# A GpSimd clear behind every four indirect transfers, and a deeper scatter pass, in a four-layer graph network

## The chip, the cores and the metric

One Trainium2 chip, one of its cores. The metric is the device time of one execution of the whole program in microseconds (us), the median of several runs. PE is TensorE's matmul side and PEld its weight loads, DVE is VectorE, ACT is ScalarE, POOL is GpSimd, SP is SyncE. POOLq, DVEq and so on are the instruction queues (sequencers) of these engines.

## The reference, cut to what matters

3125 nodes with 128 features, 100000 edges sorted by destination, four residual layers, each on the layer-normed and rectified nodes h:

```python
h = relu(layernorm(x))
x = x + L0(h)      # feature @ W; msgs = w_edge * xw[dst]; segment_sum(msgs, src); batch norm; relu; + feature
h = relu(layernorm(x))
x = x + L1(h)      # hw = einsum('ni,rio->nro', h, W); segment_sum(hw[src, rel], dst)
h = relu(layernorm(x))
x = x + L2(h)      # attention of 8 heads from x[src] and x[dst]; softmax by dst; segment_sum(x_src * alpha, dst)
h = relu(layernorm(x))
x = x + L3(h)      # Q[dst] * K[src] + edge bias; softmax by dst; segment_sum(p * V[src], dst) @ Wo + bo
```

## The kernel before, in words

**Tiles and quads.** The edges, sorted by destination, lie in tiles of 128 (one edge to a partition), each tile inside one block of 128 nodes. There are `T` = 816 tiles with padding, of which `T_FULL` = 808 can hold edges. Four tiles are a quad; `NQ` = 204 and `NQ_FULL` = 202 quads. A row of 128 indices moves with one indirect DMA of GpSimd, so each pass over the edges has 808 of these.

**Four passes.** (0a) The *scatter pass*: for each quad DVE makes four one-hot matrices of the destinations (L1055), PE turns them (L958) and ACT copies them out of PSUM (L733), PE multiplies them with the node products and so fetches the row of each edge (L968), DVE weights the rows (L1470) and copies the source number beside them (L1472), and GpSimd scatters them to the DRAM table `msgs` (L591), sorted by source. Messages wait in `msg_ring`, twelve quads long; before DVE writes a ring slot again it waits for the transfers that emptied it (`quad_out`). Up to `DEEP` = 4 one-hot quads and 4 turned quads are under way. After all transfers SP reads `msgs` back in half-groups and PE adds them up by source (L979). (1) The *relation pass*: GpSimd gathers rows of `rel_table` into `row_ring` (L607), PE adds them up with one-hots of DVE (L1587, seven quads ahead). (2) and (3) are the *attention pass* and the *transformer pass*: GpSimd gathers rows of `gat_table` and `kv_table` (both L623), and PE and DVE run a longer chain on them (turn L793, fetch L801, clear and sums L808 and L818, scores L1605 or L1630, weights L1188, sums into `acc` L1166).

**What orders GpSimd.** Its program is a plain list: a wait at the head of each quad, then four indirect DMAs. In the scatter pass the wait is on `quad_rdy` (DVE has written the quad); in the three gather passes there is none for the first twelve quads, and then one on `agg` (PE has used the ring slot). All engines are unrolled there, so no loop costs stand in between. Between passes are layer norms, node products and table writes, in which GpSimd waits.

Of the kernel before, what the change touches and what calls it, by code (L numbers as in the profile page):

```python
# [22 lines left out]
P = 128  # L23
N = 3125
F = 128
# [42 lines left out]
DEEP = 4  # L68
ENDS = 6
# [12 lines left out]
assert SPAN * 2 * F + QUAD * F + 2 * QUAD * HEADS <= T * REC and ROUNDS * SPAN == T and RING % 2 == RING % AHEAD == 0  # L82
# [3 lines left out]
def gnn(nc, a, out):  # L86
    ctx = ExitStack()
    with ctx:
        def sb(name, shape, dt=F32):
            return ctx.enter_context(nc.sbuf_tensor(name, shape, dt))  # L90

        def sem(name):
            return ctx.enter_context(nc.semaphore(name))
# [67 lines left out]
        bn = sb("bn", [P, 4, F])  # L161
        tile_sel = sb("tile_sel", [P, BODY])
# [27 lines left out]
        onehot_q = onehot[:, 0:2, :, :].rearrange("p a (b q) c -> p (a b) q c", q=QUAD)  # L190
        oht0 = SPAN * MSG + AHEAD * HALF
        onehot_tq = work[:, oht0:oht0 + DEEP * QUAD * P].rearrange("p (r q c) -> p r q c", q=QUAD, c=P)
# [76 lines left out]
        def rep(ap, n):  # L269
            return ap.rearrange("p (o k) -> p o k", o=1).to_broadcast([ap.shape[0], n, ap.shape[1]])  # L270

        def blocks_of(engine, row, first, n, top=NB):
# [81 lines left out]
        src_sub = sem("src_sub")  # L354
        centred = sem("centred")
# [23 lines left out]
        at_quad = {"0a": 0, "2": NQ, "3": NQ + NQ_FULL}  # L379
        at_got = at_quad  # L380
        n_deep = NQ + DEEP - 1
        at_oh = {"0a": 0, "0b": n_deep, "1": n_deep + NH_FULL, "2": n_deep + NH_FULL + NQ_FULL,
                 "3": n_deep + NH_FULL + 2 * NQ_FULL}
        at_turn = {"0a": 0, "2": NQ + 2, "3": NQ + 2 + NQ_FULL}
        at_oht = {"0a": 0, "2": NQ, "3": NQ + NQ_FULL}
# [130 lines left out]
        def _(pool):  # L516
# [70 lines left out]
            pool.wait_ge(gap_out, 16 * NB)  # L587
            for q in range(NQ_FULL):
                pool.wait_ge(quad_rdy, q + 1)
                for t in range(QUAD * q, QUAD * (q + 1)):  # L590
                    nc.gpsimd.indirect_dma_start(  # L591
                        msgs, bass.IndirectOffsetOnAxis(ap=idx_a[:, t:t + 1], axis=0),
                        msg_ring[:, t % SPAN, :], None, bounds_check=PLACES - 1, oob_is_err=False)\
                        .then_inc(quad_out[q % QUADS], 16)
            for k in range(QUADS):
                pool.wait_ge(quad_out[k], 16 * QUAD * quad_turns[k])
            pool.wait_ge(quad_rdy, NQ)
# [5 lines left out]
            for q in range(NQ_FULL):  # L603
                if q >= QUADS:
                    pool.wait_ge(agg, at_agg["1"] + QUAD * (q + 1) - SPAN)
                for t in range(QUAD * q, QUAD * (q + 1)):
                    nc.gpsimd.indirect_dma_start(  # L607
                        row_ring[:, t % SPAN, :], None, rel_table,
                        bass.IndirectOffsetOnAxis(ap=idx_b[:, t:t + 1], axis=0)).then_inc(quad_in[q % QUADS], 16)

            for n, table, ring in ((2, gat_table, gat_ring), (3, kv_table, kv_ring)):
                if n == 2:
                    pool.wait_ge(links_set, 1)
                else:
                    pool.wait_ge(acc_used, 1)
                nc.gpsimd.memset(acc[:, :, :], 0.0).then_inc(added, 2 * HALF)
                for i in range(2):
                    pool.wait_ge(tab_out[i], 16 * tab_at[n][i])
                for q in range(NQ_FULL):
                    if q >= QUADS:  # L620
                        pool.wait_ge(agg, at_agg[f"{n}"] + QUAD * (q + 1) - SPAN)
                    for t in range(QUAD * q, QUAD * (q + 1)):
                        nc.gpsimd.indirect_dma_start(  # L623
                            ring[:, t % SPAN, :], None, table,
                            bass.IndirectOffsetOnAxis(ap=idx_a[:, t:t + 1], axis=0)).then_inc(quad_in[q % QUADS], 16)


        @block.scalar
        def _(act):
# [99 lines left out]
            for g in range(BODIES):  # L729
                for k in range(DEEP):  # L730

                    act.wait_ge(tr_done, g * DEEP + (k + 1))
                    nc.scalar.activation(onehot_tq[:, k, :, :], ps_turn[k], ACT.Copy).then_inc(oht_rdy, 1)  # L733
# [32 lines left out]
        def _(pe):  # L766
# [187 lines left out]
            def turn(q, k):  # L954

                pe.wait_ge(oh_rdy, q + 1)
                for j in range(QUAD):
                    ins = nc.tensor.transpose(ps_turn[k % DEEP][:, j, :], onehot_q[:, k % DEEP, j, :], ident)  # L958
                ins.then_inc(tr_done, 1)
            turn(0, 0)  # L960
            turn(1, 1)
            for g in range(BODIES):
                regs = blocks_of(ENG.PE, 0, g * BODY, BODY)
                for k in range(DEEP):
                    turn(g * DEEP + (k + 2), k + 2)
                    pe.wait_ge(oht_rdy, g * DEEP + (k + 1))
                    for j in range(QUAD):
                        ins = nc.tensor.matmul(ps_got[k][:, j, :], onehot_tq[:, k, j, :],  # L968
                                               nodes[:, bass.ds(regs[QUAD * k + j], 1), :], start=True, stop=True)
                    ins.then_inc(got, 1)  # L970
            pe.wait_ge(quad_rdy, NQ)
# [70 lines left out]
        def _(dve):  # L1042
# [4 lines left out]

            def one_hots(first, k):

                V.tensor_tensor(onehot[:, k % 2, 0:QUAD, :], rep(iota[:, :], QUAD),  # L1050
                                bc(dst_local[:, bass.ds(first, QUAD)], P), ALU.is_equal).then_inc(oh_rdy, 1)

            def one_hots_deep(first, k):

                V.tensor_tensor(onehot_q[:, k % DEEP, :, :], rep(iota[:, :], QUAD),  # L1055
                                bc(dst_local[:, bass.ds(first, QUAD)], P), ALU.is_equal).then_inc(oh_rdy, 1)
# [404 lines left out]
            for k in range(DEEP - 1):  # L1461
                one_hots_deep(4 * k, k)

            def messages(g):
                for k in range(QUADS):
                    wait_if(dve, tr_done, g * QUADS + k)
                    one_hots_deep(g * SPAN + 4 * (k + DEEP - 1), k + DEEP - 1)
                    dve.wait_ge(got, g * QUADS + (k + 1))
                    wait_if(dve, quad_out[k], g * (16 * QUAD))
                    V.tensor_tensor(msg_ring[:, 4 * k:4 * k + 4, 0:F], ps_got[k % DEEP],  # L1470
                                    bc(weight[:, bass.ds(g * SPAN + 4 * k, QUAD)], F), ALU.mult)
                    V.tensor_copy(msg_ring[:, 4 * k:4 * k + 4, F], src_f[:, bass.ds(g * SPAN + 4 * k, QUAD)])\  # L1472
                        .then_inc(quad_rdy, 1)
            messages(0)
            for g in range(1, ROUNDS):
                messages(g)
# [188 lines left out]
```

## Time and profile before

| | us |
|---|---|
| median of 3 runs | 5040.42 (5033.31 to 5055.93) |
| the profiled execution | 5041.59 |
| its span in the trace | 5039.7 |

The profiled execution is 1.9 us longer than its span, and 1.2 us above the median. By stage, the span divides so (the boundaries are the first and the last transfer of each pass; the transfers are POOL's):

| stage | from to, us | length | POOL busy |
|---|---|---|---|
| sorting, node products, tile map | 0 to 286 | 286 | 55.5 |
| scatter pass | 286 to 1328 | 1042 | 795.0 |
| sums by source, batch norm, relation table | 1328 to 1624 | 296 | 0.1 |
| relation pass | 1624 to 2722 | 1098 | 851.9 |
| layer norm, attention table | 2722 to 2770 | 48 | 2.6 |
| attention pass | 2770 to 3811 | 1041 | 794.0 |
| layer norm, transformer tables | 3811 to 3901 | 90 | 3.0 |
| transformer pass | 3901 to 4967 | 1066 | 819.6 |
| output | 4967 to 5040 | 73 | 0.0 |

The busy time of an indirect DMA on POOL is the time in which the cores of GpSimd write its descriptors, not the time in which the data moves. "Idle before" in a row is the time since the end of the instruction before it on the same engine; "issue" as its releaser means that the profile shows nothing that the engine waited for.

### The profile page before, as it was taken

The page shows a single profiled execution, that of the slowest core. Times are in us where ns is not written, and L with a number is a line of the kernel's source. Part 1 is how long each engine was busy: PE and PEld are TensorE (multiplying, and loading weights), DVE is VectorE, ACT ScalarE, POOL GpSimd, SP SyncE. Part 2 cuts the span into 40 slices and gives each one's busy share as a digit, 9 for nine tenths or more (in the row PEclk, how much of TensorE's full clock was granted, in tenths as well). Part 3 has the DMA queues.
Part 4 walks back from the last instruction along what each step waited for, and adds up shares of the span by engine and source line. Part 5 has one row for each costly group of instructions (what it writes and reads, how often), then busy time and mean ns, then how long its engine had stood idle before and what let it go on. Part 6 is the DMA issues. An engine that isn't in the chain of part 4 may idle for free.

```text
span 5039.7 us, 57422 instructions
## 1 busy us (share of the span) xinstructions
PE 3105.5 (62%) x17749; PEld 2657.5 (53%) x17749; DVE 2527.0 (50%) x5806; ACT 546.4 (11%) x1135; POOL 3321.7 (66%) x3283
## 2 busy tenths in 40 slices
PE   5754454544495444333334788888886677777776
PEld 5643444443493333333333677777774565555665
DVE  7842222222374111211112566666666788888886
ACT  2211111111002000000000111111111111111111
POOL 1357777777400777777774777777772777777773
PEclk7577556567798555555555677777777899999987
DMA  4411111111482111111111222222221333333332
GB/s 107 161 37 52 51 50 51 50 49 49 157 294 109 49 49 49 46 49 49 49 49 46 54 55 55 55 56 55 55 56 43 101 101 100 101 101 100 101 100 57
DMA packets 162114, 377.33 MB, mean 75 GB/s; under 512 B 59963, under 2 KB 72132, under 8 KB 160892
## 3 DMA queue, kind: packets, MB, share of 16 engines
q0 software_dynamic: 118656, 276.72, 20.4%
q1 hardware_dynamic: 38706, 94.06, 5.2%
q8 instruction: 165, 2.70, 0.2%
q10 hardware_dynamic: 4474, 2.92, 0.2%
q14 instruction: 113, 0.93, 0.1%
HBM read 292.49 MB, written 83.61 MB: 75 GB/s over the span
## 4 chain that ended last, share of the span: by engine, by line
POOL 58%; issue 19%; PE 10%; DVE 7%; DMA 3%; DVEq 2%; POOLq 0%; ACT 0%; ACTq 0%; SPq 0%
POOL work L623 26%; POOL work L607 17%; POOL msgs L591 15%; PE banks L979 4%; PE banks L782 2%; DVEq L1046 1%; PE banks L818 1%; DMA work<-kv_table,idx_a 1%; PE banks L801 1%; DVE work L1633 1%; DVE work L1630 1%; DVE acc L1166 1%; DVE arena L1341 1%; PE banks L808 1%; DVE work L1188 0%
## 5 line engine op out<-in xcount | busy, mean ns | idle before, releaser
L607 POOL DMA_INDIRECT work<-rel_table,idx_b x808 | 851.5, 1054 | 542.9 <-DMA rel_table<-work 296.8
L623 POOL DMA_INDIRECT work<-kv_table,idx_a x808 | 819.6, 1014 | 297.6 <-issue 238.7
L591 POOL DMA_INDIRECT msgs<-work,idx_a x808 | 795.0, 984 | 290.7 <-issue 244.5
L623 POOL DMA_INDIRECT work<-gat_table,idx_a x808 | 794.0, 983 | 291.5 <-issue 245.4
L1027 PE MATMUL banks<-work,arena 128*128 128x128 f32 x1616 | 413.7, 437 | 673.7 <-DMA work<-rel_table,idx_b 673.7
L1027 PEld LDWEIGHTS banks<-work,arena 128*128 128x128 f32 x1616 | 355.7, 324 | 737.8 <-issue 737.8
L818 PE MATMUL banks<-work,arena 128*128 128x136 f32 x3232 | 575.1, 332 | 61.2 <-DVE work L1188 58.2
L1587 DVE TENSOR_TENSOR arena<-iota,dst_local 128x512 f32<-128x512 f32 x202 | 139.7, 694 | 900.8 <-PE banks L1027 900.8
L818 PEld LDWEIGHTS banks<-work,arena 128*128 128x128 f32 x3232 | 512.7, 233 | 134.0 <-issue 124.4
L958 PE MATMUL banks<-ident_w,arena 128*128 128x128 f32 x824 | 196.0, 382 | 517.1 <-DVE arena L1055 516.3
L1470 DVE TENSOR_TENSOR work<-banks,arena 128x512 f32<-128x512 f32 x204 | 141.1, 692 | 720.0 <-DMA msgs<-work,idx_a 714.3
L958 PEld LDWEIGHTS banks<-ident_w,arena 128*128 128x128 f32 x824 | 126.6, 190 | 570.0 <-DVE arena L1055 555.4
L680 ACT ACTIVATE attr<-banks 128x512 f32<-128x512 f32 x404 | 241.3, 597 | 1441.7 <-PE banks L793 1437.6
L808 PE MATMUL banks<-nil 128*128 128x272 bf16 x1616 | 374.9, 319 | 29.1 <-DVE acc L1166 20.7
L1088 DVE TENSOR_TENSOR arena<-iota,dst_local 128x512 f32<-128x512 f32 x404 | 275.9, 684 | 118.6 <-PE banks L808 116.2
L968 PE MATMUL banks<-nodes,work 128*128 x1632 | 332.8, 372 | 0.0
L1166 DVE TENSOR_TENSOR acc<-acc,banks 128x544 f32 x404 | 287.0, 710 | 66.5 <-issue 37.0
L968 PEld LDWEIGHTS banks<-nodes,work 128*128 128x128 f32 x1632 | 313.5, 285 | 0.0
L793 PE MATMUL banks<-ident_w,arena 128*128 128x128 f32 x1616 | 307.0, 322 | 3.3 <-DVE arena L1088 3.3
L801 PE MATMUL banks<-nodes,attr 128*128 x1616 | 258.6, 312 | 46.4 <-ACT attr L680 33.4
L1188 DVE TENSOR_TENSOR work<-work 128x512 f32<-128x512 f32 x404 | 276.7, 685 | 0.2 <-issue 0.2
L801 PEld LDWEIGHTS banks<-s_dst,attr 128*128 128x128 f32 x1616 | 255.6, 240 | 28.0 <-issue 27.3
(297 smaller groups left out, 4261.5 us busy)
## 6 DMA issues: line engine op xcount, KB each, us to landing
work<-msgs SPq DMA_DIRECT2D x101, 516.0 KB, 4.6
msgs<-work,idx_a POOLq DMA_INDIRECT x808, 2.3
work<-rel_table,idx_b POOLq DMA_INDIRECT x808, 2.6
work<-gat_table,idx_a POOLq DMA_INDIRECT x808, 2.6
work<-kv_table,idx_a POOLq DMA_INDIRECT x808, 2.8
rel_table<-work SPq DMA_DIRECT2D x25, 512.0 KB, 2.6
attr<-in_edge_attr SPq DMA_DIRECT2D x50, 250.0 KB
rec<-work SPq DMA_DIRECT2D x1, 6400.0 KB, 18.5
```

Source lines behind the costliest of these rows:

```text
L591: nc.gpsimd.indirect_dma_start(msgs, bass.IndirectOffsetOnAxis(ap=idx_a[:, t:t + 1], axis=0), msg_ring[:, t % SPAN, :], None, bounds_check ...
L607: nc.gpsimd.indirect_dma_start(row_ring[:, t % SPAN, :], None, rel_table, bass.IndirectOffsetOnAxis(ap=idx_b[:, t:t + 1], axis=0)).then_in ...
L623: nc.gpsimd.indirect_dma_start(ring[:, t % SPAN, :], None, table, bass.IndirectOffsetOnAxis(ap=idx_a[:, t:t + 1], axis=0)).then_inc(quad_i ...
L793: ins = nc.tensor.transpose(psT[:, q % 2, j, :], span_oh[:, q % QUADS, j, :], ident)
L801: ins = nc.tensor.matmul(psG[:, q % 2, j, 0:width], oht_ring[:, q % 2, j, :], rows(blocks[j]), start=True, stop=True)
L808: ins = nc.tensor.matmul(psA[:, 4 + 2 * h:6 + 2 * h, 0:F + HEADS], nil[:, 0:P], nil.rearrange("p (a w) -> p a w", a=2), start=first, stop= ...
L818: nc.tensor.matmul(quad_sums[:, bass.ds(places[j], 1), :], span_oh[:, q % QUADS, j, :], sum_rows(QUAD * (q % QUADS) + j), start=False, sto ...
L958: ins = nc.tensor.transpose(ps_turn[k % DEEP][:, j, :], onehot_q[:, k % DEEP, j, :], ident)
L968: ins = nc.tensor.matmul(ps_got[k][:, j, :], onehot_tq[:, k, j, :], nodes[:, bass.ds(regs[QUAD * k + j], 1), :], start=True, stop=True)
L1027: ins = nc.tensor.matmul(block_sums[:, bass.ds(blocks[QUAD * (q % QUAD) + j], 1), :], rel_oh[:, q % REL_BUFS, j, :], row_ring[:, (QUAD * q ...
L1166: V.tensor_tensor(at, at, quad_sums, ALU.add).then_inc(added, QUAD)
L1188: V.tensor_tensor(rows, rows, ex.rearrange("p s (h o) -> p s h o", o=1) .to_broadcast([P, QUAD, HEADS, HD]), ALU.mult).then_inc(wgt_rdy, 1)
```

## The change

**Behind each quad of transfers**, in all four passes, GpSimd clears `breath`, a new tile of 128 x 128 floats that nothing reads, and then waits until that clear is complete before it goes on to the next quad. That is 808 clears and 808 waits.

**The scatter pass** is written anew for DVE, PE and ACT. Up to `HOTS` = 8 one-hot quads and `TURNED` = 5 turned quads are under way, and both now lie in `work` behind the message ring (the one-hots lay in `arena` before). PE turns three quads ahead of the fetch instead of two. PE now waits explicitly for `oht_rdy` before it turns into a PSUM bank and for `quad_rdy` before it fetches into one, ACT for `got` before it overwrites a turned quad, and DVE for `tr_done` eight quads back instead of four. The pass runs over 202 quads instead of 204 on DVE, PE and ACT; the last two held no edges, and GpSimd did not send them. Their counts are taken out of the semaphore offsets of the later passes.

```diff
+HOTS = 8
+TURNED = 5
+TURN_AHEAD = 3
+        breath = sb("breath", [P, F])
-        onehot_q = onehot[:, 0:2, :, :].rearrange("p a (b q) c -> p (a b) q c", q=QUAD)
-        onehot_tq = work[:, oht0:oht0 + DEEP * QUAD * P].rearrange("p (r q c) -> p r q c", q=QUAD, c=P)
+        onehot_tq = work[:, oht0:oht0 + TURNED * QUAD * P].rearrange("p (r q c) -> p r q c", q=QUAD, c=P)
+        ohq0 = oht0 + TURNED * QUAD * P
+        onehot_q = work[:, ohq0:ohq0 + HOTS * QUAD * P].rearrange("p (r q c) -> p r q c", q=QUAD, c=P)
...
             pool.wait_ge(gap_out, 16 * NB)
+            def breathe(n):
+                nc.gpsimd.memset(breath[:], 0.0).then_inc(breathed, 1)
+                pool.wait_ge(breathed, n)
             for q in range(NQ_FULL):
                 pool.wait_ge(quad_rdy, q + 1)
...
+                breathe(q + 1)
             for k in range(QUADS):
                 pool.wait_ge(quad_out[k], 16 * QUAD * quad_turns[k])
-            pool.wait_ge(quad_rdy, NQ)
...
+                breathe(NQ_FULL + q + 1)
...
+                    breathe(n * NQ_FULL + q + 1)
...
-            for g in range(BODIES):
-                for k in range(DEEP):
-                    act.wait_ge(tr_done, g * DEEP + (k + 1))
-                    nc.scalar.activation(onehot_tq[:, k, :, :], ps_turn[k], ACT.Copy).then_inc(oht_rdy, 1)
+            for q in range(NQ_FULL):
+                act.wait_ge(tr_done, q + 1)
+                if q >= TURNED:
+                    act.wait_ge(got, q - TURNED + 1)
+                nc.scalar.activation(onehot_tq[:, q % TURNED, :, :], ps_turn[q % DEEP], ACT.Copy).then_inc(oht_rdy, 1)
...
-            turn(0, 0)
-            turn(1, 1)
-            for g in range(BODIES):
-                regs = blocks_of(ENG.PE, 0, g * BODY, BODY)
-                for k in range(DEEP):
-                    turn(g * DEEP + (k + 2), k + 2)
-                    pe.wait_ge(oht_rdy, g * DEEP + (k + 1))
...
+            for q in range(TURN_AHEAD):
+                turn(q)
+            for q in range(NQ_FULL):
+                if q % QUAD == 0:
+                    regs = blocks_of(ENG.PE, 0, q * QUAD, BODY)
+                if q + TURN_AHEAD < NQ_FULL:
+                    turn(q + TURN_AHEAD)
+                pe.wait_ge(oht_rdy, q + 1)
+                if q >= DEEP:
+                    pe.wait_ge(quad_rdy, q - DEEP + 1)
...
-            for k in range(DEEP - 1):
-                one_hots_deep(4 * k, k)
+            for q in range(HOTS - 1):
+                hot_deep(q)
+            for q in range(NQ_FULL):
+                if q + HOTS - 1 < NQ_FULL:
+                    hot_deep(q + HOTS - 1)
```

GpSimd at the start of the scatter pass, before (`DMA ... x3` are three transfers in a row; in brackets are the semaphores that an instruction waits for):

```order
52 L591 DMA msgs<-work,idx_a 104448x129 [waits quad_rdy,gap_out]
53 L591 DMA msgs<-work,idx_a 104448x129 x3
54 L591 DMA msgs<-work,idx_a 104448x129 [waits quad_rdy]
55 L591 DMA msgs<-work,idx_a 104448x129 x3
56 L591 DMA msgs<-work,idx_a 104448x129 [waits quad_rdy]
```

and after:

```order
52 L602 DMA msgs<-work,idx_a 104448x129 [waits quad_rdy,gap_out]
53 L602 DMA msgs<-work,idx_a 104448x129 x3
54 L596 MEMSET breath 128x128
55 L602 DMA msgs<-work,idx_a 104448x129 [waits quad_rdy,breathed]
56 L602 DMA msgs<-work,idx_a 104448x129 x3
57 L596 MEMSET breath 128x128
58 L602 DMA msgs<-work,idx_a 104448x129 [waits quad_rdy,breathed]
```

A clear now stands behind each four transfers, and the first transfer of the next quad waits for it. GpSimd at the start of the relation pass, after; before, 48 transfers stood there in a row without a wait:

```order
660 L596 MEMSET breath 128x128
661 L618 DMA work<-rel_table,idx_b 128x128 [waits breathed]
662 L618 DMA work<-rel_table,idx_b 128x128 x3
663 L596 MEMSET breath 128x128
664 L618 DMA work<-rel_table,idx_b 128x128 [waits breathed]
665 L618 DMA work<-rel_table,idx_b 128x128 x3
```

The rest of this pass and the two others read alike, with `agg` beside `breathed` from the thirteenth quad on. PE at the start of the scatter pass, before (L958 turns, L968 fetches, `oh_rdy` counts DVE's one-hot quads):

```order
255 L958 MATMUL banks<-ident_w,arena 128x128 [waits oh_rdy,h_out]
256 L958 MATMUL banks<-ident_w,arena 128x128 x3
257 L958 MATMUL banks<-ident_w,arena 128x128 [waits oh_rdy]
258 L958 MATMUL banks<-ident_w,arena 128x128 x3
259 L274 TENSOR_LOAD maps
260 L958 MATMUL banks<-ident_w,arena 128x128 [waits oh_rdy]
261 L958 MATMUL banks<-ident_w,arena 128x128 x3
262 L968 ISA [waits oht_rdy]
263 L968 MATMUL banks<-nodes,work 128x128
```

and after:

```order
257 L973 MATMUL banks<-ident_w,work 128x128 [waits oh_rdy]
258 L973 MATMUL banks<-ident_w,work 128x128 x3
259 L973 MATMUL banks<-ident_w,work 128x128 [waits oh_rdy]
260 L973 MATMUL banks<-ident_w,work 128x128 x3
261 L279 TENSOR_LOAD maps
262 L973 MATMUL banks<-ident_w,work 128x128 [waits oh_rdy]
263 L973 MATMUL banks<-ident_w,work 128x128 x3
264 L986 ISA [waits oht_rdy]
265 L986 MATMUL banks<-nodes,work 128x128
```

One more quad is turned ahead of the first fetch. On DVE eight one-hot quads stand in a row there instead of four, ahead of the first weighting.

## Rows read from the trace of the kernel before

**Rows 1.** The page: share of the chain of waits by engine and line

```profile
POOL 58%; issue 19%; PE 10%; DVE 7%; DMA 3%; DVEq 2%; POOLq 0%; ACT 0%; ACTq 0%; SPq 0%
```

**Rows 2.** Groups of instructions: count, busy us, mean ns, idle before and releasers

```profile
L607 POOL DMA_INDIRECT work<-rel_table,idx_b x808 | 851.5, 1054 | 542.9 <-DMA rel_table<-work 296.8
L623 POOL DMA_INDIRECT work<-kv_table,idx_a x808 | 819.6, 1014 | 297.6 <-issue 238.7
L591 POOL DMA_INDIRECT msgs<-work,idx_a x808 | 795.0, 984 | 290.7 <-issue 244.5
L623 POOL DMA_INDIRECT work<-gat_table,idx_a x808 | 794.0, 983 | 291.5 <-issue 245.4
L1470 DVE TENSOR_TENSOR work<-banks,arena 128x512 f32<-128x512 f32 x204 | 141.1, 692 | 720.0 <-DMA msgs<-work,idx_a 714.3
```

**Rows 3.** One line each: transfers' duration, ns min/median/max

```profile
L591 POOL DMA_INDIRECT msgs<-work,idx_a x808: 972/974/1477, 286.1 to 1326.2; - x162
L607 POOL DMA_INDIRECT work<-rel_table,idx_b x808: 941/947/6559, 1623.9 to 2720.5; - x162
L623 POOL DMA_INDIRECT work<-gat_table,idx_a x808: 941/947/2198, 2769.9 to 3809.1; - x162
L623 POOL DMA_INDIRECT work<-kv_table,idx_a x808: 942/949/1917, 3901.2 to 4965.8; - x162
```

**Rows 4.** POOL in order of time: start us, duration us, instruction, idle before it

```profile
0.97 0.20 POOL L518 MEMSET lower<- 128x128 f32 x1
...
2.50 0.31 POOL L524 TENSOR_SCALAR_AFFINE_SELECT ident_w<-ident_w 128x144 f32<-128x144 f32 x1 [0.16 <-POOL acc L522]
...
2720.53 0.94 POOL L607 DMA_INDIRECT work<-rel_table,idx_b  x1 [0.30 <-issue]
2721.46 3.07 POOL L616 MEMSET acc<- 128x3536 f32 x1
```

**Rows 5.** The same view, DVE and POOL: transfers that waited for DVE

```profile
123.85 0.18 DVE L1319 TENSOR_SCALAR gap_i<-gap 128x25 int32<-128x25 f32 x1
124.96 2.46 POOL L551 DMA_INDIRECT msgs<-bn,gap_i  x1 [64.70 <-DVE gap_i L1319]
...
285.09 0.17 DVE L1472 COPY work<-arena 128x4 f32<-128x4 f32 x1
286.12 1.03 POOL L591 DMA_INDIRECT msgs<-work,idx_a  x1 [44.64 <-DVE work L1472]
```

**Rows 6.** The chain of waits before the attention pass: start us, us, what

```profile
2765.40 3.79 DMA gat_table<-work
...
2769.94 0.95 POOL work L623
```

**Rows 7.** POOL in order of time: a plain DMA behind a clear

```profile
50.78 7.44 POOL L542 MEMSET work<- 128x8800 f32 x1 [46.86 <-PE banks L773]
58.17 2.08 POOL L546 DMA_DIRECT2D msgs<-bn  x1
```

**Rows 8.** DVE and POOL in order of time, in the relation pass

```profile
1704.06 0.69 DVE L1587 TENSOR_TENSOR arena<-iota,dst_local 128x512 f32<-128x512 f32 x1 [4.41 <-PE banks L1027]
1704.18 1.39 POOL L607 DMA_INDIRECT work<-rel_table,idx_b  x1 [0.30 <-issue]
1705.87 0.94 POOL L607 DMA_INDIRECT work<-rel_table,idx_b  x1 [0.30 <-issue]
```

**Rows 9.** Attention pass: busy us of each engine, granted clock, DMA share, GB/s

```profile
2770.00:3811.00 1041.00, 884.67 (x5217) 759.53 (x5216) 666.88 (x1967) 144.27 (x299) 793.98 (x808) 0.74 0.25 55
```

**Rows 10.** In order of time, where the scatter pass starts

```profile
279.11 2.49 DVE L1055 TENSOR_TENSOR arena<-iota,dst_local 128x512 f32<-128x512 f32 x4
...
284.24 1.06 PE L958 MATMUL banks<-ident_w,arena 128*128 128x128 f32 x4
...
284.48 0.69 DVE L1470 TENSOR_TENSOR work<-banks,arena 128x512 f32<-128x512 f32 x1 [2.88 <-PE banks L968]
```

More of the change, by code:

```diff
@@ L81 @@
 assert EP * EC == E and EC % (2 * ATT * ATT_BUFS) == 0 and NB % 2 == 1 and T * REC * 4 <= 56 * 1024
-assert SPAN * 2 * F + QUAD * F + 2 * QUAD * HEADS <= T * REC and ROUNDS * SPAN == T and RING % 2 == RING % AHEAD == 0
+assert SPAN * 2 * F + QUAD * F + 2 * QUAD * HEADS <= T * REC and SPAN * (F + 1) + AHEAD * HALF + (TURNED + HOTS) * QUAD * F <= T * REC and ROUNDS * SPAN == T and RING % 2 == RING % AHEAD == 0
 assert BODY * HEADS == P and CHUNKS == 3
@@ L354, in gnn @@
         src_sub = sem("src_sub")
+        breathed = sem("breathed")
         centred = sem("centred")
@@ L378, in gnn @@
         at_added = {"2": 2 * HALF, "3": T_FULL + 4 * HALF}
-        at_quad = {"0a": 0, "2": NQ, "3": NQ + NQ_FULL}
+        at_quad = {"0a": 0, "2": NQ_FULL, "3": 2 * NQ_FULL}
         at_got = at_quad
[L381 to L385, printed above, removed]
+        at_oh = {"0a": 0, "0b": NQ_FULL, "1": NQ_FULL + NH_FULL, "2": 2 * NQ_FULL + NH_FULL,
+                 "3": 3 * NQ_FULL + NH_FULL}
+        at_turn = at_quad
+        at_oht = at_quad
         quad_turns = [len(range(k, NQ_FULL, QUADS)) for k in range(QUADS)]
@@ L953, in _, with turn @@
             pe.wait_ge(h_out, NB)
-            def turn(q, k):
+            def turn(q):
                 pe.wait_ge(oh_rdy, q + 1)
+                if q >= DEEP:
+                    pe.wait_ge(oht_rdy, q - DEEP + 1)
                 for j in range(QUAD):
-                    ins = nc.tensor.transpose(ps_turn[k % DEEP][:, j, :], onehot_q[:, k % DEEP, j, :], ident)
+                    ins = nc.tensor.transpose(ps_turn[q % DEEP][:, j, :], onehot_q[:, q % HOTS, j, :], ident)
                 ins.then_inc(tr_done, 1)
-            turn(0, 0)
-            turn(1, 1)
-            for g in range(BODIES):
-                regs = blocks_of(ENG.PE, 0, g * BODY, BODY)
-                for k in range(DEEP):
-                    turn(g * DEEP + (k + 2), k + 2)
-                    pe.wait_ge(oht_rdy, g * DEEP + (k + 1))
[L967 to L971, printed above, removed]
+            for q in range(TURN_AHEAD):
[6 more added lines that the diff above has]
+                pe.wait_ge(oht_rdy, q + 1)
+                if q >= DEEP:
+                    pe.wait_ge(quad_rdy, q - DEEP + 1)
+                for j in range(QUAD):
+                    ins = nc.tensor.matmul(ps_got[q % DEEP][:, j, :], onehot_tq[:, q % TURNED, j, :],
+                                           nodes[:, bass.ds(regs[QUAD * (q % QUAD) + j], 1), :], start=True, stop=True)
+                ins.then_inc(got, 1)
+            pe.wait_ge(quad_rdy, NQ_FULL)
             zero_blocks(True)
@@ L1046, in drain @@
                 dve.drain()
[L1048 to L1056, printed above, removed]
             def layernorm(n):
@@ L1459, in _, with hot_deep @@
             V.tensor_scalar(idx_a[:, 0:T], fields[:, 0, :], float(PLACES), None, ALU.add).then_inc(tiles_set, 1)
-            for k in range(DEEP - 1):
-                one_hots_deep(4 * k, k)
[L1464 to L1476, printed above, removed]
+            def hot_deep(q):
+                if q >= HOTS:
+                    dve.wait_ge(tr_done, q - HOTS + 1)
+                V.tensor_tensor(onehot_q[:, q % HOTS, :, :], rep(iota[:, :], QUAD),
+                                bc(dst_local[:, QUAD * q:QUAD * q + QUAD], P), ALU.is_equal).then_inc(oh_rdy, 1)
+            for q in range(HOTS - 1):
[3 more added lines that the diff above has]
+                    hot_deep(q + HOTS - 1)
+                k = QUAD * (q % QUADS)
+                dve.wait_ge(got, q + 1)
+                if q >= QUADS:
+                    dve.wait_ge(quad_out[q % QUADS], 16 * QUAD * (q // QUADS))
+                V.tensor_tensor(msg_ring[:, k:k + QUAD, 0:F], ps_got[q % DEEP],
+                                bc(weight[:, QUAD * q:QUAD * q + QUAD], F), ALU.mult)
+                V.tensor_copy(msg_ring[:, k:k + QUAD, F], src_f[:, QUAD * q:QUAD * q + QUAD]).then_inc(quad_rdy, 1)
             dve.wait_ge(tr_done, at_turn["2"])
```

## The prediction

> **What bounds the kernel now.** I read the chain of waits first: POOL holds 58% of the span and "issue" 19% [rows 1]. The costliest groups say what that is: the indirect transfers of the four passes, 808 in each, with some 245 us of "issue" idle before each group, which is 0.30 us for each transfer [rows 2]. A transfer takes 0.974 us (median) in the scatter pass and 0.947 to 0.949 in the gather passes [rows 3]; with the 0.30 it comes to 1.25 to 1.28 us, a quad to 5.0 or 5.1, and 202 quads to the 1041 to 1098 us that a pass lasts. Nothing else is due in the passes: GpSimd waits for no other engine to speak of, and in the scatter pass DVE's weighting sat idle for 714 us waiting for transfers to empty the ring of twelve quads [rows 2]. So every us put on GpSimd's list within a pass is a us of the result, and what is made faster on DVE, PE or ACT in the scatter pass is worth nothing.
>
> A second thing to see is that the mean of a transfer is above its median [rows 2, 3]. The excess is 808 times 0.107 = 86 us in the relation pass, 53 in the transformer pass, 29 in the attention pass and 8 in the scatter pass, 176 us in all. Where it comes from: the transfer that starts beside DVE's one-hots takes 1.39 us, its neighbour 0.94 [rows 8]. In the relation pass nearly every quad has one such.
>
> **The deeper scatter pass.** Its cover is the full ring: DVE is twelve quads ahead of GpSimd, whether four or eight one-hot quads are under way. The two quads that go held no edges, and GpSimd never sent them. The start pays a little: PE turns one more quad before its first fetch, 1.06 us, and DVE makes four more one-hot quads, 2.49 us, which fit into its 2.88 us of idle time before the first weighting [rows 10]. I take +1 us, bounds 0 and 3. If the cover were gone, that is if GpSimd's quad became shorter than the chain of DVE, PE and ACT that fills the ring, depth would begin to matter; but GpSimd's quad gets longer here.
>
> **The clears.** A clear of 128 x 128 floats takes 0.20 us, and one queued behind a transfer starts at its end, without the 0.30 [rows 4]. So the 808 clears alone are 0.20 each, 162 us.
>
> **The waits** are the larger part. Today GpSimd's queue holds the next transfers while the cores still work on this one, and only 0.30 us shows between them. The wait for `breathed` empties that queue after each quad: the first transfer of the next quad, and the three behind it, can't be taken up before the clear is complete. I read three of the transfers that were released while GpSimd stood still. DVE's L1472 ended at 285.26 and the transfer started at 286.12, 0.86 us later; L1319 ended at 124.03 and its transfer started at 124.96, 0.93 later [rows 5]; the write of `gat_table` landed at 2769.19 and the gather started at 2769.94, 0.75 later [rows 6]. I take 0.86 for the scatter pass, since it is the same instruction, and 0.75 for the gathers, for the same reason. The other three of a quad follow at 0.30 as now.
>
> So the gap from a quad's last transfer to the next quad's first goes from 0.30 to 0.20 + 0.86 = 1.06 in the scatter pass, +0.76, and to 0.20 + 0.75 = 0.95 in the gathers, +0.65. The last clear of a pass is hidden by the landing of the last transfers, so 201 count in each pass: 201 x 0.76 = 153 us and 3 x 201 x 0.65 = 392 us, together 545.
>
> Bounds for the clear with its wait: above, 0.93 instead of 0.75 or 0.86, which is 0.20 + 0.93 - 0.30 = 0.83 a quad, 667 us. Below, only the semaphore's own way is exposed: GpSimd started L524 0.16 us after its own L522 had ended [rows 4]. If the transfer were already prepared and only its 0.30 came behind that, a quad would pay 0.20 + 0.16 = 0.36, 289 us. Lower still, the 0.30 may run beside the clear (rival three).
>
> The Trainium skill's page "DMA: Bandwidth & Descriptors", section "Anatomy of one DMA — SWDGE (gpsimd) path", gives about 50 ns for the sequencer's dispatch of such a DMA. By that, the wait would expose 0.16 + 0.05 + 0.30 and a quad would pay 0.41 instead of 0.65 or 0.76, some 330 us in all; the 0.75 to 0.93 us measured here [rows 5, 6] speak against it, and the sum goes by them.
>
> **The collisions with DVE.** They move, since DVE's one-hots are released by PE, and PE by the landing of a transfer. A quad gets longer while transfers fill 3.8 us of it as before, so a one-hot meets one a little less often. Bounds: all 176 us gone; or every one of the 606 gather quads pays 1.39 - 0.95 = 0.44 [rows 8], 267 us, which is 91 more than now. I take no change, as the pattern depends on a phase that I can't work out.
>
> **Sum.** 5041.6 (the profiled execution) + 545 + 1 = 5588, against its median 1.2 less: 5587. With the bounds: 5041.6 + 289 - 176 = 5155 at the lowest, 5041.6 + 667 + 3 + 91 = 5803 at the highest; the waits measured here [rows 5, 6] lie near the middle, and the forecast's own range is 5430 to 5760.
>
> **Rivals.** *One: the wait hides most of itself.* The instruction behind the wait is decoded ahead and held, so that only 0.16 us of the semaphore and the 0.30 show. For it: when many transfers are queued, a gap of 0.30 is all that shows. Against it: those that waited [rows 5, 6] had 45 to 65 us in which to be decoded ahead, and still took 0.75 to 0.93. It gives 289 us, 5330.
>
> *Two: PE becomes the bound.* A thinner stream of transfers lets TensorE's granted clock fall from the 0.74 of the attention pass towards 0.5, its 1.2 GHz level. PE is busy 885 of 1041 us there [rows 9]; if all of that grew with the clock, it would be 885 x 0.74 / 0.5 = 1309 us, against the 1041 + 131 = 1172 of the new pass. It would decide from a clock under 0.56, and cost up to 137 us more: 5650 to 5725. Against it: a busier PE was granted 2.4 GHz part of the time in this very pass.
>
> *Three, on the other side: the clear takes the place of the 0.30.* A DMA that follows a clear starts at 58.17, before the clear's end at 58.22 [rows 7]: its lead-in ran beside the clear. If this held here as well, the gap would stay near 0.30, the clears would be free, and the shifted phase could take all 176 us of collisions: 4866 us, and up to 5010 where part is left. It decides from less than 176 / 804 = 0.22 us added to a quad. Against it: that DMA did not wait for the clear in front of it, and these do.
>
> *Four: the edit does in sum nothing*, with a quad that pays 0.2 us and collisions that go: 5015 to 5065.
>
> **How the numbers follow.** The full exposure of the wait 0.61 (5430 to 5760), rival one 0.14 (5200 to 5430), rival two 0.05 (it ends within or just above the first), rival three 0.15, rival four 0.05. The predicted time is the first's, 5587. The range leaves out rivals three and four, 0.20: 5200 to 5760. Differences under 0.5% are about what a measurement of this kernel can't tell from none. Faster by more 0.15, within it 0.05, slower 0.80.
>
> **What would show it.** Right: the clear at about 0.20 us with no idle time before it; the first transfer of each quad idle for 0.75 to 0.9 us, on POOL's own clear, 800 times; the other three at 0.30; passes of about 1195 (scatter), 1230, 1172 and 1197 us; DVE in the scatter pass still waiting for transfers. Rival one shows 0.4 to 0.5 before the first transfer. Rival three shows 0.30 or less in all and a mean close to the median. Rival two shows POOL waiting for PE's L808 in the attention pass, at a clock near 0.5. What would prove all of this wrong is a transfer whose own duration differs from 0.95 once it follows a clear: no row of the trace has one.

## The result and the profile after

The changed kernel takes 5351.07 us, median of 8 runs (5345.76 to 5366.89), the kernel before 5038.78 us (5031.46 to 5055.93, 8 runs). The ratio is 1.0622, with a 95% interval of 1.0605 to 1.0639: the change made the kernel 312 us slower. The profiled execution has a span of 5342.6 us, 302.9 more than before.

The transfers' groups of the page (count, busy us, mean ns, idle before) correspond to those of [rows 2]:

```profile
L618 POOL DMA_INDIRECT work<-rel_table,idx_b x808 | 816.9, 1011 | 534.9 <-DMA rel_table<-work 295.6
L602 POOL DMA_INDIRECT msgs<-work,idx_a x808 | 843.4, 1044 | 394.2 <-issue 194.8
L635 POOL DMA_INDIRECT work<-kv_table,idx_a x808 | 831.1, 1029 | 290.3 <-issue 184.7
L635 POOL DMA_INDIRECT work<-gat_table,idx_a x808 | 809.9, 1002 | 284.5 <-issue 184.8
...
L1484 DVE TENSOR_TENSOR work<-banks,arena 128x512 f32<-128x512 f32 x202 | 139.7, 692 | 903.7 <-DMA msgs<-work,idx_a 902.6
```

The transfers' busy time went from 3260.1 to 3301.3 us in all (the first number behind the bar, added up over the four passes), 41 us more. The relation pass lost 35 of its 86 us of excess, the scatter pass gained 48, the transformer and the attention pass 12 and 16. The last two are no more than what varies anyway: with the same code and no clears, the attention pass of the kernel with the deeper scatter pass alone (below) has 809.3 us, 15 more than the kernel before. DVE's weighting in the scatter pass still waits for transfers, 903 us now.

POOL's waits say what the clears cost beside their own time (us in total, times, longest):

```profile
POOL msgs L602 <- POOL breath L596: 156.7, 201, 0.9
POOL work L635 <- POOL breath L596: 107.3, 396, 0.3
POOL work L618 <- POOL breath L596: 54.5, 201, 0.3
```

In the scatter pass the first transfer of a quad comes 0.78 us after the clear, in the relation pass 0.27. POOL and DVE in order of time in the scatter pass (start, duration, instruction, idle before it):

```profile
700.27 0.97 POOL L602 DMA_INDIRECT msgs<-work,idx_a  x1 [0.30 <-issue]
701.22 0.24 POOL L596 MEMSET breath<- 128x128 f32 x1
702.24 0.97 POOL L602 DMA_INDIRECT msgs<-work,idx_a  x1 [0.78 <-POOL breath L596]
...
703.44 0.69 DVE L1473 TENSOR_TENSOR work<-iota,dst_local 128x512 f32<-128x512 f32 x1
703.52 1.45 POOL L602 DMA_INDIRECT msgs<-work,idx_a  x1 [0.30 <-issue]
705.27 0.97 POOL L602 DMA_INDIRECT msgs<-work,idx_a  x1 [0.30 <-issue]
```

and POOL in the relation pass:

```profile
1904.71 1.25 POOL L618 DMA_INDIRECT work<-rel_table,idx_b  x1 [0.30 <-issue]
1905.96 0.22 POOL L596 MEMSET breath<- 128x128 f32 x1
1906.45 0.95 POOL L618 DMA_INDIRECT work<-rel_table,idx_b  x1 [0.27 <-POOL breath L596]
```

The gap between two quads, from the end of one's last transfer to the start of the next one's first, was 0.30 us. It is now 1.00 in the scatter pass (the clear starts 0.02 us ahead of the transfer's recorded end) and 0.22 + 0.27 = 0.49 in the gathers (the attention and the transformer pass read the same). So 201 x 0.70 = 140 us and 603 x 0.19 = 115 us, and 41 of the transfers themselves. One thing more stands in the trace: in every 18th quad of the scatter pass, ten times in all, the second transfer comes 1.33 us (once 1.39) behind the first instead of 0.30, which is 10 us. That makes 306 us for the four passes, and the stretches between them are 4 us shorter: 303, the growth of the span. The balance closes. Three things were open: why the same wait costs 0.78 in one pass and 0.27 in three, whether the new scatter pass has a part in its own 48 us of collisions, and what a collision is.

### The profile page after: what moved, and what is told of

Read it like the earlier page. It is cut to its first block and busy times, and to the rows that moved or that the text cites. A ratio compares the mean times of both kernels' runs of the same rounds, so it can differ in the third digit from the quotient of the medians.

```text
span 5342.6 us, 59510 instructions
## 1 busy us (share of the span) xinstructions
PE 3206.7 (60%) x17717; PEld 2733.4 (51%) x17717; DVE 2523.5 (47%) x5797; ACT 545.3 (10%) x1133; POOL 3543.5 (66%) x4091
## 5 line engine op out<-in xcount | busy, mean ns | idle before, releaser
L618 POOL DMA_INDIRECT work<-rel_table,idx_b x808 | 816.9, 1011 | 534.9 <-DMA rel_table<-work 295.6
L602 POOL DMA_INDIRECT msgs<-work,idx_a x808 | 843.4, 1044 | 394.2 <-issue 194.8
L635 POOL DMA_INDIRECT work<-gat_table,idx_a x808 | 809.9, 1002 | 284.5 <-issue 184.8
L986 PE MATMUL banks<-nodes,work 128*128 x1616 | 385.0, 414 | 607.9 <-DVE work L1486 607.9
L1045 PEld LDWEIGHTS banks<-work,arena 128*128 128x128 f32 x1616 | 355.9, 324 | 743.3 <-issue 743.3
L986 PEld LDWEIGHTS banks<-nodes,work 128*128 128x128 f32 x1616 | 330.8, 303 | 679.9 <-issue 679.9
L831 PEld LDWEIGHTS banks<-work,arena 128*128 128x128 f32 x3232 | 529.5, 240 | 119.3 <-issue 107.0
L821 PE MATMUL banks<-nil 128*128 128x272 bf16 x1616 | 384.3, 326 | 27.9 <-DVE acc L1174 20.1
L806 PE MATMUL banks<-ident_w,arena 128*128 128x128 f32 x1616 | 311.3, 326 | 3.4 <-DVE arena L1096 3.4
L814 PEld LDWEIGHTS banks<-s_dst,attr 128*128 128x128 f32 x1616 | 272.9, 255 | 44.0 <-issue 43.9
L814 PE MATMUL banks<-s_dst,attr 128*128 x1616 | 268.4, 294 | 29.4 <-ACT attr L693 16.6
L814 PEld LDWEIGHTS banks<-nodes,attr 128*128 128x128 f32 x1616 | 243.4, 231 | 54.3 <-issue 54.3
```

The lines of the kernel that those rows point to most:

```text
L602: nc.gpsimd.indirect_dma_start(msgs, bass.IndirectOffsetOnAxis(ap=idx_a[:, t:t + 1], axis=0), msg_ring[:, t % SPAN, :], None, bounds_check ...
L618: nc.gpsimd.indirect_dma_start(row_ring[:, t % SPAN, :], None, rel_table, bass.IndirectOffsetOnAxis(ap=idx_b[:, t:t + 1], axis=0)).then_in ...
L635: nc.gpsimd.indirect_dma_start(ring[:, t % SPAN, :], None, table, bass.IndirectOffsetOnAxis(ap=idx_a[:, t:t + 1], axis=0)).then_inc(quad_i ...
L806: ins = nc.tensor.transpose(psT[:, q % 2, j, :], span_oh[:, q % QUADS, j, :], ident)
L814: ins = nc.tensor.matmul(psG[:, q % 2, j, 0:width], oht_ring[:, q % 2, j, :], rows(blocks[j]), start=True, stop=True)
L821: ins = nc.tensor.matmul(psA[:, 4 + 2 * h:6 + 2 * h, 0:F + HEADS], nil[:, 0:P], nil.rearrange("p (a w) -> p a w", a=2), start=first, stop= ...
```

## The experiments

**Theory.** A wait holds up the first instruction behind it. In the scatter pass that is a MOVE that puts the bound of the transfer's indices into a register, and the transfer can't be decoded until the MOVE has run. The gathers have no bound and no MOVE; their wait sits on the transfer, which is decoded ahead and held. **Rivals**: the scatter's gap is long because it writes DRAM or also waits for DVE; and the deeper pass, not the clears, brings DVE's one-hots onto the transfers.

The kernel before was run anew beside each batch of experiments: 5040.00 us for the first four, 5036.83 for the last four. The ratios below are to these.

### Each half of the change alone

The kernel before with the clears only:

```diff
+        breath = sb("breath", [P, F])
...
+            def breathe(n):
+
+                nc.gpsimd.memset(breath[:], 0.0).then_inc(breathed, 1)
+                pool.wait_ge(breathed, n)
...
+                breathe(q + 1)
...
+                breathe(NQ_FULL + q + 1)
...
+                    breathe(n * NQ_FULL + q + 1)
```

> The kernel before with the clears and their waits in all four passes, and its own scatter pass (four one-hot and four turned quads). Theory: the whole change of time is on GpSimd's list, so this takes what the changed kernel takes, 5345 to 5360 us, and its scatter pass also shows 0.78 us before the first transfer of each quad and collisions of some 0.4 us with DVE in three quads of four. Rival (the deeper scatter pass makes DVE's one-hots fall on GpSimd's transfers, and the 56 us of excess there are its own doing): 5300 to 5315 us, the transfers' mean in the scatter pass stays at 0.984 us.

Measured: 5350.48 us, ratio to before 1.0614 (1.0582 to 1.0645). Its scatter transfers, over the old pass of DVE, PE and ACT, have a mean of 1052 ns:

```profile
L598 POOL DMA_INDIRECT msgs<-work,idx_a x808 | 850.3, 1052 | 396.3 <-issue 193.5
```

The deeper scatter pass only, that is the changed kernel without the three calls of `breathe`:

> The changed kernel without the clears and their waits: the deeper scatter pass alone. Theory: the message ring of twelve quads hides it, 5038 to 5043 us, within 0.2% of before. Rival (its one-hots collide more with the transfers): 5070 to 5095 us, the transfers' mean in the scatter pass 1.03 to 1.05 us.

Measured: 5040.49 us, ratio 1.0002 (0.9989 to 1.0015), the same as before. Its scatter transfers, and DVE's wait for them:

```profile
L602 POOL DMA_INDIRECT msgs<-work,idx_a x808 | 786.5, 973 | 290.0 <-issue 244.3
```

```profile
DVE work L1481 <- DMA msgs<-work,idx_a: 705.4, 187, 4.6
```

So the clears with their waits are the whole change of time, and the collisions of the scatter pass come with them too: 1052 ns without the deeper pass, 973 with it alone. The ring of twelve quads hides the depth, as its 705 us of waiting show.

### Where the wait sits

The bound put into a register once, ahead of the pass:

```diff
+            last_place = pool.to_reg(PLACES - 1)
...
-                        msg_ring[:, t % SPAN, :], None, bounds_check=PLACES - 1, oob_is_err=False)\
+                        msg_ring[:, t % SPAN, :], None, bounds_check=last_place, oob_is_err=False)\
```

> The changed kernel, with the bound of the scatter's indirect DMA put into a register once, ahead of the pass, instead of by a MOVE ahead of each transfer. Theory (the wait for the clear sits on that MOVE, and the transfer can be taken up only after it; in the gathers it sits on the transfer itself, which is already decoded and held): the first transfer of a scatter quad now starts 0.27 us after the clear's end instead of 0.78, 201 x 0.51 = 103 us less, 5245 to 5260 us. Rival (a scatter to DRAM, or its wait for DVE's quad, is what takes 0.78): no change, 5345 to 5360 us.

Measured: 5169.23 us, ratio 1.0251 (1.0229 to 1.0272). POOL and DVE in the scatter pass:

```profile
701.98 0.25 POOL L597 MEMSET breath<- 128x128 f32 x1
702.51 0.97 POOL L603 DMA_INDIRECT msgs<-work,idx_a  x1 [0.28 <-POOL breath L597]
703.43 0.69 DVE L1485 TENSOR_TENSOR work<-banks,arena 128x512 f32<-128x512 f32 x1 [3.93 <-DMA msgs<-work,idx_a]
703.78 0.97 POOL L603 DMA_INDIRECT msgs<-work,idx_a  x1 [0.30 <-issue]
704.04 0.16 DVE L1487 COPY work<-arena 128x4 f32<-128x4 f32 x1
704.11 0.69 DVE L1474 TENSOR_TENSOR work<-iota,dst_local 128x512 f32<-128x512 f32 x1
```

The gap after the clear is 0.28 instead of 0.78, on the same scatter to DRAM with the same wait for DVE's quad: the rival falls. The time lies below the expected range: it fell by 182 us where 103 were expected, because the collisions went as well (the group's mean is 972 ns now, not 1044; 58 us), and with them nine of the ten long gaps behind a quad's first transfer (9 us); some 12 us are spread over the rest. DVE's one-hots follow the weighting, which is released by the landing of a transfer. With the shorter gap they start 0.33 us after a transfer's start instead of 0.08 before it in the rows shown (0.18 before it in the median of the 149 transfers that the changed kernel's scatter pass has lengthened), and that late they no longer lengthen it.

The queue's own rows show where the wait sits. The MOVEs of the scatter pass over the whole pass, in the kernel before and in the changed one, and those of the changed one from 701.1 to 703.5 us (count, ns min/median/max, first and last start):

```profile
L591 POOLq MOVE  x808: 29/29/29, 285.3 to 1310.5; - x162
L602 POOLq MOVE  x808: 29/29/29, 282.5 to 1518.7; - x162
L602 POOLq MOVE  x4: 29/29/29, 701.5 to 703.3; - x4
```

In the kernel before the last MOVE runs 15.7 us ahead of the last transfer (1326.2, [rows 3]): the queue has passed some twelve transfers ahead of the one at work. In the changed kernel the clear above ends at 701.46, the MOVE runs at 701.5, and its transfer starts at 702.24. It is so in all 201 quads behind a clear: 0.03 us from the clear's end to the MOVE, 0.74 from the MOVE to its transfer. In the gathers the wait for `agg` is an instruction of its own in the queue, and it tells how far the queue has come. From 1906 to 1907 us of the changed kernel:

```profile
L616 POOLq EVENT_SEMAPHORE  x1: 17/17/17, 1906.2 to 1906.2; - x1
```

This is the wait at the head of the 18th quad, and the 17th quad's first transfer, the one that the clear held up, starts only at 1906.45. So the queue had passed all four transfers of the held quad before the first of them started, which it could not do in the scatter pass.

The opposite: a bounds check that never fires on the three gathers.

```diff
-                        bass.IndirectOffsetOnAxis(ap=idx_b[:, t:t + 1], axis=0)).then_inc(quad_in[q % QUADS], 16)
+                        bass.IndirectOffsetOnAxis(ap=idx_b[:, t:t + 1], axis=0),
+                        bounds_check=NB * P * NREL - 1, oob_is_err=False).then_inc(quad_in[q % QUADS], 16)
...
-                            bass.IndirectOffsetOnAxis(ap=idx_a[:, t:t + 1], axis=0)).then_inc(quad_in[q % QUADS], 16)
+                            bass.IndirectOffsetOnAxis(ap=idx_a[:, t:t + 1], axis=0),
+                            bounds_check=NB * P - 1, oob_is_err=False).then_inc(quad_in[q % QUADS], 16)
```

> The changed kernel, with a bounds check on the three gathers too (it never fires), so that each transfer there has a MOVE of the bound ahead of it as in the scatter pass. Theory: the gap from clear to transfer goes from 0.27 to 0.78 us in 603 quads, 308 us more, and if the check itself makes a transfer 0.027 us longer (0.974 against 0.947 us), 2424 x 0.027 = 65 us more: 5650 to 5730 us. Rival (the gathers' gap is short because they read DRAM): 5345 to 5420 us with the gap at 0.27.

Measured: 5739.51 us, ratio 1.1382 (1.1351 to 1.1412), 9 us over the expected range, since a check costs 0.05 us a transfer and not 0.027 (below). The view of its L618 shows the MOVEs on POOL's queue (x808: one for each transfer; ns min/median/max), the timeline the gap:

```profile
L618 POOLq MOVE  x808: 29/29/29, 1821.1 to 3030.7; - x162
L618 POOL DMA_INDIRECT work<-rel_table,idx_b x808: 993/1000/7469, 1821.9 to 3033.8; - x162
```

```profile
2006.11 0.22 POOL L596 MEMSET breath<- 128x128 f32 x1
2007.10 1.00 POOL L618 DMA_INDIRECT work<-rel_table,idx_b  x1 [0.77 <-POOL breath L596]
2008.41 1.00 POOL L618 DMA_INDIRECT work<-rel_table,idx_b  x1 [0.30 <-issue]
```

The gathers now pay the scatter's 0.77, and some ten long gaps a pass as well (1.3 us behind a quad's first transfer). Is it the MOVE itself? The same bounds check in the kernel before, without clears:

> The kernel before, without clears, with the bounds check on the three gathers. Theory: the MOVE of the bound is hidden while transfers are queued, so the gap between transfers stays 0.30 us; only the check's own work shows, which in the kernel with clears and bounded gathers made a transfer 1.00 instead of 0.947 us: 2424 x 0.053 = 128 us more than before, 5150 to 5180 us. Rival (the MOVE costs some 0.5 us by itself for each transfer or quad, wait or no wait): 5400 us or more.

Measured: 5171.12 us, ratio 1.0267 (1.0248 to 1.0286), as the theory had it. The gaps stay at 0.30 and the transfers get longer:

```profile
L607 POOLq MOVE  x808: 29/29/29, 1617.2 to 2712.3; - x162
L607 POOL DMA_INDIRECT work<-rel_table,idx_b x808: 992/997/6569, 1618.0 to 2728.2; - x162
```

```profile
POOL work L607 <- issue: 246.1, 807, 0.3
```

A MOVE costs nothing while transfers are queued: the last one runs 15.9 us ahead of the last transfer here, and 3.1 us in the kernel with clears. It costs 0.5 us a quad when a wait sits on it. The check itself costs 0.05 us for each transfer, wait or no wait.

### The clear without its wait, and a shorter clear

Two scraps cleared in turn, each with a wait for the clear of the quad before, long complete:

```diff
-        breath = sb("breath", [P, F])
+        breath = sb("breath", [P, 2, F])
...
-                nc.gpsimd.memset(breath[:], 0.0).then_inc(breathed, 1)
-                pool.wait_ge(breathed, n)
+                nc.gpsimd.memset(breath[:, n % 2, :], 0.0).then_inc(breathed, 1)
+                if n > 1:
+                    pool.wait_ge(breathed, n - 1)
```

> The changed kernel, with two scraps cleared in turn, and behind each quad a wait for the clear of the quad before, which is long complete. It has the clears without the exposure of the wait. Theory (in the gathers the wait cost nothing: 0.22 us of clear and then the same lead-in as ever): gaps of 0.22 + 0.27 us in all four passes, 5155 to 5190 us. Rival three of the prediction (a transfer's lead-in runs beside the clear in front of it when it need not wait): 0.30 us or less in all, 5000 to 5050 us. Rival four (a wait held on the transfer costs part of the 0.27): in between, 5060 to 5140 us.

Measured: 5098.09 us, ratio 1.0126 (1.0100 to 1.0151). POOL in the scatter pass:

```profile
703.20 0.23 POOL L596 MEMSET breath<- 128x128 f32 x1
703.60 0.97 POOL L603 DMA_INDIRECT msgs<-work,idx_a  x1 [0.17 <-POOL breath L596]
704.87 0.97 POOL L603 DMA_INDIRECT msgs<-work,idx_a  x1 [0.30 <-issue]
```

It came out in between, as rival four of the expectation had it. From the end of a quad's last transfer to the next one's first it is 0.38 us in all four passes instead of 0.30, 804 x 0.08 = 64 us, and the transfers are 11 us shorter in all (3249.3 us of busy time); 61 us were measured. So part of the lead-in of a transfer (0.13 of the 0.30) runs beside a clear that it need not wait for; a wait held on the transfer adds 0.11, a wait on the MOVE another 0.5. The MOVE stands there in the scatter pass of this kernel too, with a wait on it that is already met: it runs 5.3 us ahead of its transfer and costs nothing. In none of the four passes did the clear make a gap shorter than it was.

A clear of 128 x 1, with the wait as in the changed kernel:

```diff
-                nc.gpsimd.memset(breath[:], 0.0).then_inc(breathed, 1)
+                nc.gpsimd.memset(breath[:, 0:1], 0.0).then_inc(breathed, 1)
```

> The changed kernel with a clear of 128 x 1 instead of 128 x 128 floats. Theory: the clear's length is on the path one for one, about 0.11 us (as the clear of 128 x 8 at the program's start) instead of 0.225: 808 x 0.115 = 93 us less, 5240 to 5270 us, and the waits' gaps stay 0.78 and 0.27. Rival (the clear's length is hidden and only the break in the queue costs): 5345 us or more.

Measured: 5259.37 us, ratio 1.0442 (1.0423 to 1.0461). The clear takes 0.12 us, the gap behind it stays 0.78:

```profile
705.15 0.12 POOL L596 MEMSET breath<- 128x1 f32 x1
706.06 0.97 POOL L602 DMA_INDIRECT msgs<-work,idx_a  x1 [0.78 <-POOL breath L596]
```

The clear's length is on the path one for one, as expected: 0.11 us less for each of 804 is 88 us, and 92 were measured.

### What a collision is

The last is made from the kernel before. In the relation pass, from quad 96 on, DVE compares the destinations with an iota in a PSUM bank that is free by then, instead of the one in SBUF:

```diff
+        rel_iota = spare_bank[:, 0:P]
...
+                if q == 96:
+                    V.tensor_copy(rel_iota, iota[:, :])
+                    drain()
-                V.tensor_tensor(rel_oh[:, q % REL_BUFS, :, :], rep(iota[:, :], QUAD),
+                V.tensor_tensor(rel_oh[:, q % REL_BUFS, :, :], rep(rel_iota if q >= 96 else iota[:, :], QUAD),
```

> The kernel before, but in the relation pass DVE reads the iota of its one-hots from PSUM instead of SBUF from quad 96 on; nothing else is changed. Theory (a DVE instruction with both inputs in SBUF holds up the transfer that starts beside it): the last 106 quads of the pass lose their 0.40 us each, 42 us, 4990 to 5003 us, and the transfers of the pass's second half have their mean at their median, while those of the first half still show one of 1.35 us in four. Rival (any DVE instruction that writes SBUF at that moment does it, or its coming after PE's matmuls): 5035 to 5045 us with both halves alike.

Measured: 4997.06 us, ratio 0.9923 (0.9909 to 0.9936), faster than both kernels, and 40 us of the 42 expected. DVE and POOL in order of time, before quad 96:

```profile
1909.81 0.69 DVE L1592 TENSOR_TENSOR arena<-iota,dst_local 128x512 f32<-128x512 f32 x1 [4.28 <-PE banks L1029]
1909.93 1.39 POOL L609 DMA_INDIRECT work<-rel_table,idx_b  x1 [0.30 <-issue]
```

and after it:

```profile
2420.96 0.69 DVE L1592 TENSOR_TENSOR arena<-banks,dst_local 128x512 f32<-128x512 f32 x1 [4.22 <-PE banks L1029]
2421.09 0.94 POOL L609 DMA_INDIRECT work<-rel_table,idx_b  x1 [0.30 <-issue]
```

and the transfers' group over the second half of the pass, 2150 to 2720 us:

```profile
L609 POOL DMA_INDIRECT work<-rel_table,idx_b x414 | 390.6, 943 | 126.2 <-issue 126.2
```

DVE's instruction is as long, writes the same place and falls on the transfer in the same way; with one of its inputs in PSUM the transfer keeps its 0.94 us. So it is with the others: 103 of the 106 one-hots from PSUM are at work when a transfer starts, begun 0.14 us ahead of it in the median, and the transfers' median is 944 ns; of the kernel before, 187 one-hots from SBUF are, begun 0.13 us ahead, and the median is 1374 ns. The mean of the whole second half is 943 ns, where the kernel before had 1041 in the same stretch:

```profile
L607 POOL DMA_INDIRECT work<-rel_table,idx_b x424 | 441.5, 1041 | 129.3 <-issue 129.3
```

So it is the second SBUF input that holds up a transfer, by 0.4 us. The scatter pass of the kernel before agrees: 147 of its weightings, with one input in PSUM, are at work when a transfer starts, begun 0.16 us ahead of it in the median, and none of these transfers takes over 0.98 us. The rows also say how long a transfer is held: in both passes it ends 0.82 to 0.84 us after DVE's one-hot does (703.44 + 0.69 against 703.52 + 1.45; 1909.81 + 0.69 against 1909.93 + 1.39), so the earlier the one-hot started, the less it adds.

The Trainium skill's page "SBUF — State Buffer", section "Who interferes with whom", says that a `tensor_tensor` with both inputs in SBUF contends with GpSimd's reads, and with one SBUF input it does not; these rows agree. The same section says that such an instruction was not seen to stall a DMA; for the indirect DMAs here it does, and the measurement decides. The attention and the transformer pass were not treated so.

## Why the prediction was right, and where its size was off

**The range.** The 5351 us lie within 5200 to 5760, but not in the part of it that the prediction held likeliest, 5430 to 5760 with a chance of 0.61: they lie in the part given to rival one, 5200 to 5430 with 0.14. The direction and the path were right by their mechanism; the predicted 5587 is 236 us too high, for the most part by one term.

**Bound.** That GpSimd's list is the path in all four passes held: clears, gaps and transfers make the 306 us by which the passes grew, and the deeper scatter pass alone changed nothing (5040.49 us).

**The deeper pass.** +1 us was forecast. From the start of the first one-hot to the first weighting it was 5.37 us [rows 10], and is now 6.03, +0.7:

```profile
275.59 4.89 DVE L1473 TENSOR_TENSOR work<-iota,dst_local 128x512 f32<-128x512 f32 x8
281.62 0.69 DVE L1484 TENSOR_TENSOR work<-banks,arena 128x512 f32<-128x512 f32 x1 [1.14 <-PE banks L986]
```

The cover named, the full ring, is what hid the rest.

**The clears.** 0.20 us each was forecast, and no idle time ahead of them; they took 0.22 to 0.24, with none, and in the scatter pass 0.22 of it lies behind the transfer's end.

**The wait in the scatter pass.** 0.86 us was forecast and 0.78 measured; with the clear +0.76 against +0.70 a quad, 153 against 140 us. The ten long gaps, 10 us, were not foreseen. No row shows what ends them; they stand where the MOVEs are held behind the clears (as many with the clears alone, ten to twelve a pass with bounded gathers) and nowhere in the kernel before.

**The wait in the gathers: the term that was mis-sized.** The prediction took 0.75 us, and so 392 us for 603 quads; it was 0.27 and 115 us. That is 277 us too much, and 13 in the scatter pass. The collisions (41) and the long gaps (10) went the other way, and the stretches between the passes, for which +1 us was forecast, became 4 us shorter. That leaves 244 in the profiled executions, against 236 between 5587 and the median of 5351. What was misread is [rows 5, 6]. L551, and L591 behind L1472, have a bounds check, so what they show is a wait with a MOVE behind it; they price the scatter pass only. And the gather that started at 2769.94 was preceded by two waits, for two landings: the later landing was the one awaited by an instruction of its own ahead of the transfer, as the chain of waits of the kernel before shows (start us, us, what):

```profile
2769.22 0.02 POOLq L618
2769.23 0.71 issue
2769.94 0.95 POOL work L623
```

In all three GpSimd had stood idle for 45 us or more and the transfer still took 0.75 to 0.93 to start, and the prediction held that against *rival one*, "the instruction behind the wait is decoded ahead and held". For the gathers rival one is what happened, and for the scatter pass the forecast. Rival one's own time of 5330 us lies near the 5351 measured, but that is luck of the sum: it had 0.36 us for each quad, where 0.19 and 0.70 were measured.

**The collisions.** No change was forecast, between 176 us fewer and 91 more; the sum is 41 more. That the phase decides was right: with the shorter gap of the kernel with the bound in a register, the scatter's 58 us went again. That a longer quad meets one-hots a little less often held for the relation pass (35 us less) and not for the scatter pass (48 more).

**Rivals two to four.** PE did not become the bound: the attention pass went from 1041 to 1096 us (3 of them behind its last transfer) at a granted clock of 0.73, 0.74 before [rows 9], and POOL waited for PE's L821, which is L808 before, for 1.6 us in all:

```profile
2970.50:4067.00 1096.50, 900.95 (x5229) 773.10 (x5228) 659.43 (x1969) 144.27 (x299) 854.29 (x1010) 0.73 0.23 52
```

Rival three rested on [rows 7], a DMA that started beside the clear ahead of it. The part of it that is true showed once the wait was gone (0.17 instead of 0.30), and even then the clear costs more than it hides. By the Trainium skill's page "DMA: Bandwidth & Descriptors", section "Anatomy of one DMA — SWDGE (gpsimd) path", with its 50 ns for a dispatch, the prediction had 330 us for clears and waits. The 255 measured are made of +0.19 and +0.70 a quad, and neither agrees with the 0.41 that this price gives: where the queue is empty, in the scatter pass, 0.74 us pass from the MOVE to the start of its transfer.

*Rival four*, a change that does nothing in sum, is out by 300 us.

## What to carry to other kernels

Where GpSimd's indirect transfers are the bound, as here, everything on its list adds up one for one, and what a wait costs depends on the instruction that it lands on: held on the transfer itself some 0.1 us, on a register MOVE ahead of it 0.6 us. Put bounds into a register once and look which instruction a wait sits on before pricing it from rows that look alike. Where the transfers' mean is above their median, look at what DVE does beside them: one input moved to PSUM for half of one pass gave 0.8% here.

## What the runs showed of the hardware

- A wait between GpSimd's clear and its next indirect DMA shows as a gap of 0.27 to 0.28 us when it is held on the DMA, 0.77 to 0.78 when it is on the MOVE of the DMA's bound, and 0.16 to 0.17 when it is met long before. With no wait to stop it the queue passes a MOVE 15.6 us ahead of its transfer (median of the scatter pass before), with the wait on the MOVE 0.74 us.
- A bounds check makes a gather of 128 rows 0.05 us longer (997 against 947 ns), though it never fires.
- A DVE `tensor_tensor` of 128 x 512 with both inputs in SBUF that starts 0.05 to 0.2 us ahead of a transfer of GpSimd makes it some 0.4 to 0.5 us longer; one that starts 0.3 us after it does not, nor does one with an input in PSUM.
- Not separated: why a wait that is held on the transfer still costs 0.1 us more than none, and what ends the long gap of every 18th quad.
